# Second layer of a two-layer decoder: two attention passes per batch in a loop, against one woven block

## The chip, the cores and the metric

The kernel runs on one core of one Trainium2 chip. The metric is the device time of one execution in microseconds (us). The engines are TensorE (PE, with its weight loads PEld), VectorE (DVE), ScalarE (ACT), GpSimd (POOL) and SyncE (SP), which here issues most of the transfers.

## The reference, cut to what matters

Two layers work on x of 4 batches x 512 tokens x 512 features; the change lies in the second one, whose two attentions are these (layer norms and residual adds stand around each):

```python
# L1_attn: polynomial attention, 16 heads of 32 features, degree 4, causal
q, k, v = jnp.split(x @ w_qkv, 3, axis=-1)
q, k = layernorm(apply_rope(q)), layernorm(apply_rope(k))   # per head
a = jnp.tril(jnp.einsum('bhnd,bhmd->bhnm', q, k) ** 4)
x = _layernorm(x + (a / a.sum(-1, keepdims=True) @ v) @ w_out)
# L1_xattn: softmax attention, 16 heads of x over 4 key/value heads of ctx, causal
q, k = rope(rms_norm(x)), rope(rms_norm(ctx))
attn = softmax(where(causal, q @ k.T * scale, -1e30))
x = _layernorm(x + (attn @ ctx) @ w_out.T)
```

The softmax pass of a batch needs the finished rows of its polynomial pass. Different batches are independent of each other.

## The kernel before, in words

The program has three parts, one after the other: the first layer (`first_layer`, L1393 on), the second layer (`second_layer`, L1470 on) and a mixture of experts (`mixture`). Tiles are 128 rows (P); a batch is NT = 4 blocks of 128 tokens, and KC = 4 chunks of 128 features.

**First layer.** One block. Each engine's instructions are written by two generators (`mix_*` for batch b+1, `ffn_*` for batch b), each of which yields a planned time before every piece; `weave` merges them by planned time and so fixes the order on each engine ahead of the run. The planned times set the order and nothing else: what an instruction waits for are semaphores.

**Second layer.** A block of its own loads the weights and constants (L1493 to L1507: x3T of batch 0, w_qkv, w_oatt, w_oxatt and seven small tensors, all from SP, waited for together). Then a hardware loop over the 4 batches (`nc.Fori`) runs `polynomial_pass`, a block that clears the semaphores (`again`), `softmax_pass`, and `again`. A block begins when every engine has left the one before.

`polynomial_pass` has all eight PSUM banks. Rows stage: for each of 4 token blocks, PE projects q and k (L814, 8 matmuls, banks 0 to 3, two sets) and v (banks 4, 5); DVE rotates (L960 to L963, `rotate`), POOL adds (L936), DVE and POOL take out the mean per head (L968, L939), ACT squares (L894), DVE sums (L975), ACT makes the inverse root (L896, L899), DVE scales (L981), and PE turns the rows (L836, banks 6, 7). Steps stage: 32 steps n (4 groups of 4 heads, 2 pairs of heads, 4 key blocks i), each 512 - 128 i queries wide. PE scores two heads (L875) into banks 2(n%2) and 2(n%2)+1, ACT squares both into the tile sq (L928), POOL masks the diagonal (L945), DVE squares again (L998), and PE weighs (`weigh`, L863): v and a tile of ones, 32 columns each, two heads per step, into numerator and denominator banks (4, 5 or 6, 7 by turns of the group). `attended` (L128, L131) divides in four pieces per group on DVE. Then the output projection (L105, `project_attended`), the residual and the norm (L1008, `norm_rows`).

`softmax_pass` has all eight banks too. Head: per token block root mean squares on ACT (L1142 to L1149), norm and rotation on DVE (L1237 to L1229), adds on POOL, a repeat of k on ACT (L1156), turns on PE (L1063, L1068). Steps: 32 steps n (8 pairs of heads, 4 query blocks, 128 (j+1) keys wide). PE scores two heads (L1082) plus a causal term (L1085) into banks 2(n%2) and 2(n%2)+1; DVE takes the row maximum (L1250); ACT takes the two exponentials (L1180); PE turns them (`turn`, L1097), first head into bank 4, second into bank 5; DVE keeps the first (L1257), ACT the second (L1187); once per pair PE weighs (L1112) into banks 6 and 7; per group of four heads ACT inverts the denominator by logarithm and exponential (L1194, L1196) and DVE divides (L1264). Tail: projection, norm, turns, and stores of x5 and x5T (L1289, L1292).

So each score lies in one of two sets of banks by turns:

```python
last = nc.tensor.matmul(st.ps[:, 2 * (n % 2) + q, 0:S - i * P], ...   # L875
nc.tensor.matmul(st.ps[:, bank + q, 0:w], ...                          # L1082, bank = 2 * (n % 2)
st.ps[:, TURN_BANK + q, at * P:(at + 1) * P]                           # L1097, TURN_BANK = 4
```

## Time and profile before

| what | us |
|---|---|
| median of 3 runs (lowest to highest) | 2996.81 (2986.12 to 2998.99) |
| the profiled execution, its own time | 2993.94 |
| span of that execution, first to last instruction | 2992.4 |
| busy in the span: PE / DVE / ACT / POOL | 2660.6 / 1345.3 / 761.4 / 744.2 |
| mean granted clock of TensorE (1 is 2.4 GHz) | 0.903 |

The profiled execution is 2.9 us under the median. The time is 1.5 us more than the span. "Busy" of PE counts from a matmul's start to its modelled end, pipelined ones together; a half of the granted clock (0.5) is 1.2 GHz. A window row gives, for a stretch of the span, each engine's busy time, the mean granted clock and the busy share of the transfers.

### The profile page before, as it was taken

To read this page: it belongs to the slowest core of one execution; us is meant where nothing else is said; L and a number is where in the kernel's file an instruction comes from. 1 tells how busy PE (TensorE), PEld (TensorE's weight loads), DVE (VectorE), ACT (ScalarE), POOL (GpSimd) and SP (SyncE) were. 2 spreads that over 40 slices of the span, in tenths; PEclk is the share of its full clock that TensorE was granted. 3 is DMA by queue.
4 is the path that set the end of the run, shared out by engine and by line. 5 is a ranking of instruction groups with operands and counts; after the bars stand their busy time and mean duration, and the time that the engine had idled before them with its cause. 6 is when DMAs were issued, how large, how long until landed. Compare 5 with 4: busy or idle time off the path is not lost. (4 is left out here: it accounts for less than half of the span.)

```text
span 2992.4 us, 32223 instructions
## 1 busy us (share of the span) xinstructions
PE 2660.6 (89%) x9905; PEld 1219.1 (41%) x9906; DVE 1345.3 (45%) x2107; ACT 761.4 (25%) x1567; POOL 744.2 (25%) x789
## 2 busy tenths in 40 slices
PE   6779989989988697888988797979799899999987
PEld 2233443443444233433433343334344355555543
DVE  5738538539521355446534654465130122222237
ACT  1021231131121134423423352334100011111122
POOL 5416217227110211031003202210053022222245
PEclk7679989999989797989789889979899999999998
DMA  9000040040030200000010001000632156655446
GB/s 316 0 14 4 0 141 4 0 127 1 1 112 28 109 1 15 27 20 15 1 47 0 14 1 46 1 14 1 227 137 88 40 171 200 220 195 186 151 121 192
DMA packets 124357, 223.62 MB, mean 75 GB/s; under 512 B 10880, under 2 KB 63104, under 8 KB 124256
## 3 DMA queue, kind: packets, MB, share of 16 engines
q1 hardware_dynamic: 98656, 138.29, 14.1%
q0 software_dynamic: 25600, 83.91, 8.3%
q8 instruction: 72, 1.18, 0.2%
q14 instruction: 29, 0.24, 0.0%
HBM read 208.41 MB, written 88.08 MB: 99 GB/s over the span
## 5 line engine op out<-in xcount | busy, mean ns | idle before, releaser
L519 DVE TENSOR_TENSOR_SCAN h<-ps,u 128x512 f32<-128x512 f32 x256 | 302.9, 1213 | 56.5 <-POOL u L476 56.3
L476 POOL TENSOR_TENSOR u<-xpT,dbc 128x512 f32<-128x512 f32 x224 | 276.9, 1267 | 132.0 <-ACT dbc L430 131.3
L1973 PE MATMUL ps_expert<-w_gu,rowsT 128*128 x768 | 268.6, 494 | 4.9 <-DMA w_dn<-in_w_dn 4.9
L814 PE MATMUL ps<-w_qkv,x_inT 128*128 128x512 f32 x384 | 182.1, 632 | 52.7 <-PEq L1492 27.8
L1993 PE MATMUL ps_expert<-w_dn,hT_exp 96*128 x384 | 180.8, 593 | 0.6 <-DVE hT_exp L2032 0.6
L936 POOL TENSOR_TENSOR sq<-sq,r_rows 128x1024 f32<-128x1024 f32 x16 | 37.6, 2348 | 553.5 <-DVE r_rows L963 553.5
L1973 PEld LDWEIGHTS ps_expert<-w_gu,rowsT 128*128 128x128 f32 x768 | 139.7, 192 | 84.3 <-issue 7.8
L998 DVE TENSOR_TENSOR sq<-sq 128x1024 f32<-128x1024 f32 (+3 forms) x128 | 105.6, 835 | 137.0 <-POOL sq L945 137.0
L1250 DVE TENSOR_REDUCE nmx<-ps 128x2 f32<-128x256 f32 (+3 forms) x128 | 105.5, 824 | 114.6 <-PE ps L1085 113.4
L1180 ACT ACTIVATE pr<-ps,nmx 128x128 f32<-128x128 f32 (+3 forms) x256 | 120.7, 522 | 129.4 <-DVE nmx L1250 129.4
L2069 POOL DMA_DIRECT2D expert_out<-y_exp x96 | 52.3, 545 | 351.4 <-ACT y_exp L2047 345.0
L814 PEld LDWEIGHTS ps<-w_qkv,x_inT 128*128 128x128 f32 x384 | 77.3, 206 | 144.2 <-issue 144.2
L650 PE MATMUL ps<-xT,w_1a 128*128 128x512 f32 x256 | 132.2, 648 | 0.0
L928 ACT ACTIVATE sq<-ps 128x1024 f32<-128x1024 f32 (+3 forms) x128 | 89.6, 703 | 165.8 <-PE ps L875 165.6
L1082 PE MATMUL ps<-x_rowsT,qT 32*128 32x384 f32 (+3 forms) x512 | 127.4, 580 | 2.7 <-ACT qT L1163 2.7
L1097 PE MATMUL ps<-ident,pr 128*128 128x128 f32 x640 | 115.8, 307 | 13.9 <-ACT pT L1187 8.1
L2027 DVE TENSOR_TENSOR h_exp<-silu,ps_expert 128x192 f32<-128x192 f32 x96 | 34.0, 354 | 203.6 <-ACT silu L2053 203.6
L665 PE MATMUL ps<-w_0b,hT 128*128 128x512 f32 x256 | 122.8, 612 | 0.0
L945 POOL TENSOR_SCALAR_AFFINE_SELECT sq<-sq 128x256 f32<-128x256 f32 x128 | 59.6, 467 | 250.6 <-ACT sq L928 250.6
L650 PE MATMUL ps<-xT,w_0a 128*128 128x512 f32 x256 | 120.2, 600 | 0.0
L665 PE MATMUL ps<-w_1b,hT 128*128 128x512 f32 x256 | 118.9, 606 | 0.0
L353 PE MATMUL ps<-h,ones_at 128*32 128x512 f32 x512 | 82.1, 719 | 30.0 <-DVE h L519 30.0
(271 smaller groups left out, 4300.9 us busy)
## 6 DMA issues: line engine op xcount, KB each, us to landing
w_gu<-in_w_gu SPq DMA_DIRECT2D x96, 768.0 KB
w_dn<-in_w_dn SPq DMA_DIRECT2D x96, 384.0 KB
expert_rows<-zeros SPq DMA_DIRECT2D x4, 6144.0 KB, 25.8
rows<-expert_rows POOLq DMA_DIRECT2D x96, 256.0 KB, 3.1
expert_out<-y_exp POOLq DMA_DIRECT2D x96, 256.0 KB, 2.3
x_inT<-x3T SPq DMA_DIRECT2D x5, 1024.0 KB, 5.6
x_inT<-in_xT SPq DMA_DIRECT2D x4, 1024.0 KB, 5.8
x<-in_x SPq DMA_DIRECT2D x4, 1024.0 KB, 6.6
```

Source lines behind the costliest of these rows:

```text
L476: nc.gpsimd.tensor_tensor(A.u[:, i % RING, :], A.xpT[:, c, :], A.dbc[:, s % 2, :], ALU.mult).then_inc(sem["product"], 1)
L519: nc.vector.tensor_tensor_scan(A.h[:, i % HRING, :], decay_ps[:, c, s:s + 1].to_broadcast([P, S]), A.u[:, i % RING, :], 0.0, ALU.mult, ALU ...
L650: last = nc.tensor.matmul(st.ps[:, 4 + f % 2, :], up[:, k, f * P:(f + 1) * P], XT[:, k, :], start=(k == 0), stop=(k == KC - 1))
L665: last = nc.tensor.matmul(st.ps[:, 6 + j % 2, :], F.hT[:, f, j * P:(j + 1) * P], down[:, f, :], start=(f == 0), stop=(f == NF - 1))
L814: last = nc.tensor.matmul(st.ps[:, bank, :], st.xT_in[:, k, j * P:(j + 1) * P], st.w_qkv[:, k, n * E:(n + 1) * E], start=(k == 0), stop=(k ...
L998: nc.vector.tensor_tensor(part, part, part, ALU.mult).then_inc(sem["weighed"], 1)
L1082: nc.tensor.matmul(st.ps[:, bank + q, 0:w], qT[part, g, j * P:(j + 1) * P], kT[part, g, 0:w], start=True, stop=False, tile_position=(hh * ...
L1097: last = nc.tensor.transpose(st.ps[:, TURN_BANK + q, at * P:(at + 1) * P], pr[:, n % 2, q, i * P:(i + 1) * P], st.ident[:, :])
L1180: nc.scalar.activation(pr[:, n % 2, q, 0:w], st.ps[:, 2 * (n % 2) + q, 0:w], ACT.Exp, bias=nmx[:, n % 4, q:q + 1]).then_inc(sem["exped"], 1)
L1250: nc.vector.tensor_reduce(nmx[:, n % 4, :], st.ps[:, 2 * (n % 2):2 * (n % 2) + 2, 0:w], AX_X, ALU.max, negate=True).then_inc(sem["max_read ...
L1973: last = nc.tensor.matmul(ps[:, 2 + p, 0:2 * INNER], rowsT[:, p, k, :], w_gu[:, bass.ds(at, 1), k, :].rearrange("p a n -> p (a n)"), start ...
L1993: last = nc.tensor.matmul(ps[:, 6 + p, :], hT[:, p, c, :], w_dn[0:HALF_IN, bass.ds(at, 1), c, :].rearrange("p a n -> p (a n)"), start=(c = ...
```

## The change

The loop, the clearing blocks and the load block go. The second layer becomes one block in which, on every engine, `poly_*` (polynomial attention of batch b+1) and `soft_*` (softmax attention of batch b) are written by generators and merged by `weave`, with a planned period of 175 per batch. Batch 0's polynomial pass stands alone at the front, batch 3's softmax pass alone at the end. Semaphores count on over the batches (`poly_nth`, `soft_nth`).

- **PSUM.** poly has banks 0 to 3: q, k, v in 0, 1, 2 and both turns in bank 3; in the steps every score goes to banks 0 and 1, numerators to 2, denominators to 3. soft has banks 4 to 7: every score to 4 and 5, both turns to bank 6, numerator and denominator to the two halves of bank 7. So `score` waits for the square (poly: `squared` n) or exponentials (soft: `exped` 2n) of the step just before, and the second head's turn waits for the keep of the first (`kept_0`).
- **Steps.** poly's masking, second square and weighing go by 16 macro steps m of four heads (POOL on 4 x 128 columns, DVE on up to 2048, PE four heads beside each other); scores and first squares stay at two heads. DVE's reciprocals go: ACT inverts a group's whole denominator (Ln, Exp of 128x512), DVE divides once per group. soft inverts and divides per pair of heads (64 partitions) in place of per four heads.
- **Loads.** In the first layer's last batches SP also loads w_oatt into w_in, x3T of batch 0, w_oxatt into w_o and w_qkv into `st.large` (the memory of the tiles h and u), each behind a wait for the last reader. The second layer's block loads the seven small tensors; ACT and DVE wait for them, PE's first projection for a signal that SP gives after issuing them.

The diff, cut to its core:

```diff
+                    yield base + MixPlan.row(0)
+                    sp.wait_ge(mixed["xp_psum"], mix_nth("xp_psum", NB - 1, KC))
+                    sp.dma_start(st.w_oatt[:, :, :], weights(T["w_oatt"])).then_inc(st.loaded["next"], 16)
+                    sp.dma_start(st.xT_in[:, :, :], T["x3T"][0].rearrange("(k p) t -> p k t", p=P)
+                                 ).then_inc(st.loaded["next"], 16)
+                    sp.wait_ge(mixed["out_psum"], mix_nth("out_psum", NB - 1, NT))
+                    sp.dma_start(st.w_oxatt[:, :, :], weights(T["w_oxatt"])).then_inc(st.loaded["next"], 16)
+                    yield base + PERIOD
+                    sp.wait_ge(mixed["x_ready"], mix_nth("x_ready", NB - 1, 2 * NT))
+                    sp.dma_start(st.w_qkv[:, :, :], weights(T["w_qkv"])).then_inc(st.loaded["next"], 16)
...
+SECOND_PERIOD = 175.0
...
+class PolyPlan:
+
+    rows = staticmethod(lambda j: 16.5 * j)
+    step = staticmethod(lambda m: 74.5 + 4.3 * m)
+    early = 142.3
+    out = 147.0
+    final = staticmethod(lambda j: 154.0 + 2 * j)
...
+    def project_rows_of(j, n, time):
+        for k in range(KC):
+            yield base + time + 0.86 * k
+            if k == 0 and n == 0:
+                if j:
+                    pe.wait_ge(sem["qk_rotated"], nth("qk_rotated", b, 3 * j))
+                else:
+                    pe.wait_ge(sem["xT_loaded"], nth("xT_loaded", b, 16))
+                    if b:
+                        pe.wait_ge(sem["row_ready"], nth("row_ready", b - 1, NT))
+            if k == 0 and n == 2 and j:
+                pe.wait_ge(sem["v_ready"], nth("v_ready", b, j))
+            last = nc.tensor.matmul(st.ps[:, n, :], st.xT_in[:, k, j * P:(j + 1) * P],
+                                    st.w_qkv[:, k, n * E:(n + 1) * E], start=(k == 0), stop=(k == KC - 1))
...
+    def score(m, pair):
+        g, i = m // NT, m % NT
+        n = 2 * m + pair
+        if n == 0:
+            pe.wait_ge(sem["qk_rotated"], nth("qk_rotated", b, 3 * NT))
+            pe.wait_ge(sem["q_kept"], nth("q_kept", b, NT))
+            pe.wait_ge(sem["k_kept"], nth("k_kept", b, NT))
+        else:
+            pe.wait_ge(sem["squared"], nth("squared", b, n))
+        for q in range(2):
+            part = slice((2 * pair + q) * HD, (2 * pair + q + 1) * HD)
+            last = nc.tensor.matmul(st.ps[:, q, 0:S - i * P], A.kT[part, g, i * P:(i + 1) * P], A.qT[part, g, i * P:S],
+                                    start=True, stop=True, tile_position=((2 * pair + q) * HD, 0))
+        last.then_inc(sem["qk_psum"], 1)
...
+    def weigh(m):
+        g, i = m // NT, m % NT
+        w = S - i * P
+        pe.wait_ge(sem["weighed"], nth("weighed", b, m + 1))
+        if i == 0 and g:
+            pe.wait_ge(sem["o_ready"], nth("o_ready", b, g))
+        for bank in (2, 3):
+            for hh in range(HG):
+                head = g * HG + hh
+                weights = A.v[:, i, head * HD:(head + 1) * HD] if bank == 2 else st.ones[:, 0:HD]
+                last = nc.tensor.matmul(st.ps[hh * HD:(hh + 1) * HD, bank, i * P:S], weights,
+                                        A.sq[:, m % 2, hh, 0:w], start=(i == 0), stop=(i == NT - 1),
+                                        tile_position=(0, hh * HD))
...
+    for m in range(MACRO):
+        yield base + M.step(m)
+        score(m, 0)
+        yield base + M.step(m) + 1.9
+        score(m, 1)
+        if m:
+            yield base + M.step(m) + 2.5
+            weigh(m - 1)
...
+class SoftPlan:
+
+    head = staticmethod(lambda j: 5.0 * j)
+    step = staticmethod(lambda n: 24.0 + 15.4 * (n // NT) + (0.0, 2.6, 6.0, 10.2)[n % NT])
+    out = staticmethod(lambda j, k: 150.0 + 2.4 * j + 0.86 * k if k < KC - 1 else 158.4 + 0.4 * j)
+    final = staticmethod(lambda j: 161.5 + 2 * j)
...
+            pe.wait_ge(sem["exped"], nth("exped", b, 2 * n))
+        for q in range(2):
+            hh = 2 * (pair % 2) + q
+            part = slice(hh * HD, (hh + 1) * HD)
+            nc.tensor.matmul(st.ps[:, 4 + q, 0:w], A.qT[part, g, j * P:(j + 1) * P], A.kT[part, g, 0:w],
...
+    def turn(n, q):
+        j = n % NT
+        pe.wait_ge(sem["exped"], nth("exped", b, 2 * n + q + 1))
+        if q == 0 and n:
+            pe.wait_ge(sem["kept_1"], nth("kept_1", b, n))
+        if q == 1:
+            pe.wait_ge(sem["kept_0"], nth("kept_0", b, n + 1))
...
+    def weigh(pair, i):
+        g = pair // 2
+        if i == 0:
+            pe.wait_ge(sem["kept_0"], nth("kept_0", b, NT * (pair + 1)))
+            pe.wait_ge(sem["kept_1"], nth("kept_1", b, NT * (pair + 1)))
+            if pair:
+                pe.wait_ge(sem["o_ready"], nth("o_ready", b, pair))
+        for what in range(2):
+            weights = ctx[:, i, g * HD:(g + 1) * HD] if what == 0 else st.ones[:, 0:HD]
+            for q in range(2):
+                at = ((2 * (pair % 2) + q) * HD + what * P // 2) % P
+                last = nc.tensor.matmul(st.ps[at:at + HD, 7, i * P:S], weights, keys_of(A, pair, q, i),
+                                        start=(i == 0), stop=(i == NT - 1), tile_position=(0, at))
...
+    def invert(pair):
+        half = P // 2 * (1 - pair % 2)
+        act.wait_ge(sem["pv_done"], nth("pv_done", b, pair + 1))
+        if pair:
+            act.wait_ge(sem["o_ready"], nth("o_ready", b, pair))
+        rden = A.rden[half:half + P // 2, :]
+        nc.scalar.activation(rden, st.ps[half:half + P // 2, 7, :], ACT.Ln).then_inc(sem["den_log"], 1)
+        act.wait_ge(sem["den_log"], nth("den_log", b, pair + 1))
+        nc.scalar.activation(rden, rden, ACT.Exp, scale=-1.0).then_inc(sem["den_ready"], 1)
...
-        with nc.Fori(0, NB) as b:
-            def again():
-                with nc.Block() as block:
-                    clear(nc, sem, block)
-            polynomial_pass(nc, st, sem, T, b)
-            again()
-            softmax_pass(nc, st, sem, T, b)
-            again()
...
+            @block.tensor
+            def _(pe):
+                weave(joined(poly_tensor(nc, st, poly, pe, b) for b in range(NB)),
+                      joined(soft_tensor(nc, st, soft, pe, b) for b in range(NB)))
...
+        st.large = sb("large", [P, HRING + RING, S])
+        st.w_qkv = st.large.rearrange("p a d -> p (a d)").rearrange("p (k n) -> p k n", k=KC)
+        st.w_oatt, st.w_oxatt = st.w_in, st.w_o
```

**PE, step sections.** Before, a stretch of the polynomial steps with its waits (sq are the squared scores), then of the softmax steps (pr are exponentials, pT their turned copies):

```order
L875 MATMUL ps<-qT,kT 128x256 [waits squared]
L875 MATMUL ps<-qT,kT 128x256
L863 MATMUL ps<-sq,v 32x512 [waits weighed]
L863 MATMUL ps<-sq,v 32x512
L863 MATMUL ps<-sq,ones 32x512 x2
L875 MATMUL ps<-qT,kT 128x128 [waits squared]
```

```order
L1097 MATMUL ps<-ident,pr 128x128 [waits kept_0,exped]
L1097 MATMUL ps<-ident,pr 128x128
L1097 MATMUL ps<-ident,pr 128x128 [waits kept_1,exped]
L1097 MATMUL ps<-ident,pr 128x128
L1082 MATMUL ps<-x_rowsT,qT 128x512 [waits exped]
L1082 MATMUL ps<-x_rowsT,qT 128x512
L1085 MATMUL ps<-causal_b,ident_b 128x128 x2
```

Now the same section of the first woven period (L1249 soft's score, L963 poly's score, L1264 soft's turns of both heads, L977 poly's weighing):

```order
L1249 MATMUL ps<-soft_kT,soft_qT 128x384 x2
L1252 MATMUL ps<-causal_b,ident_b 128x128 x2
L963 MATMUL ps<-poly_qT,poly_kT 128x512 x2
L1264 MATMUL ps<-ident,pr 128x128 x4
L963 MATMUL ps<-poly_qT,poly_kT 128x512 x2
L977 MATMUL ps<-sq,v 32x128 x4
L977 MATMUL ps<-sq,ones 32x128 x4
L1249 MATMUL ps<-soft_kT,soft_qT 128x512 x2
L1252 MATMUL ps<-causal_b,ident_b 128x128 x2
L963 MATMUL ps<-poly_qT,poly_kT 128x384 x2
L1264 MATMUL ps<-ident,pr 128x128 x6
L963 MATMUL ps<-poly_qT,poly_kT 128x384 x2
```

The two passes alternate instruction by instruction, and a weighing is four matmuls wide where it was two; the turns of both heads stand side by side (x4, x6), with the wait for `kept_0` in their middle.

**DVE, the same section.** Before, in the polynomial steps; now, in the first woven period:

```order
L998 TENSOR_TENSOR sq<-sq 128x1024 [waits masked]
L998 TENSOR_TENSOR sq<-sq 128x2x384 [waits masked]
L998 TENSOR_TENSOR sq<-sq 128x2x256 [waits masked]
L128 RECIPROCAL rden<-ps 128x128 [waits pv_done]
L131 TENSOR_TENSOR qT<-ps,rden 128x128 [waits den_ready]
```

```order
L1476 COPY pT<-ps 128x3x128 [waits soft_turned_0]
L1140 TENSOR_TENSOR sq<-sq 128x4x384 [waits poly_masked]
L1469 TENSOR_REDUCE nmx<-ps 128x2 [waits soft_exped,soft_qk_psum]
L1476 COPY pT<-ps 128x4x128 [waits soft_turned_0]
L1140 TENSOR_TENSOR sq<-sq 128x4x256 [waits poly_masked]
```

The reciprocals are gone, poly's square (L1140) is of four heads, and soft's row maximum (L1469) and keep (L1476) stand between two of poly's squares in one queue.

## Rows read from the trace of the kernel before

**Rows 1.** Windows by stage: us, busy of PE, PEld, DVE, ACT, POOL; clock, DMA share, GB/s.
```profile
995.30:1052.30 57.00, 50.64 (x128) 23.73 (x128) 24.58 (x28) 15.26 (x25) 19.56 (x8) 0.89 0.07 23
1052.30:1117.00 64.70, 63.16 (x368) 21.58 (x368) 39.02 (x55) 22.40 (x32) 14.90 (x32) 0.95 0.00 1
1131.00:1158.70 27.70, 10.35 (x38) 6.25 (x36) 19.64 (x41) 14.52 (x41) 8.53 (x8) 0.61 0.13 39
1158.70:1244.00 85.30, 81.78 (x574) 41.12 (x575) 43.93 (x69) 43.99 (x101) 0.00 (x0) 0.83 0.00 1
1244.00:1274.40 30.40, 19.13 (x85) 9.11 (x83) 10.07 (x19) 7.04 (x16) 0.00 (x0) 0.88 0.19 70
1274.40:1551.60 277.20, 236.97 (x1233) 107.36 (x1233) 146.09 (x228) 102.99 (x218) 42.99 (x48) 0.87 0.05 17
```

**Rows 2.** Timeline from the first layer's last store to the second layer's first matmul.
```profile
968.17 0.37 SPq L761 DMA_DIRECT2D x3T<-xT  x1
...
976.54 7.03 SPq L1499 DMA_DIRECT2D head_ln<-in_head_ln  x1
...
987.48 0.60 SPq L1499 DMA_DIRECT2D causal<-in_causal  x1
...
995.33 2.04 PE L814 MATMUL ps<-w_qkv,x_inT 128*128 128x512 f32 x2 [27.82 <-PEq L1492]
```

**Rows 3.** The second layer's last store: one line's instructions, first and last start.
```profile
L1292 SPq DMA_DIRECT2D x5T<-x_rowsT x4: 389/389/393, 1266.8 to 2099.7; - x4
```

**Rows 4.** Timeline of PE: an output projection.
```profile
1247.48 14.00 PE L105 MATMUL ps<-w_oxatt,qT 128*128 128x512 f32 x32
```

**Rows 5.** Timeline of PE: one cycle of four polynomial steps.
```profile
1062.79 1.13 PE L875 MATMUL ps<-qT,kT 32*128 32x512 f32 x4
...
1066.87 1.05 PE L863 MATMUL ps<-sq,v 128*32 128x512 f32 x4
...
1068.71 0.49 PE L875 MATMUL ps<-qT,kT 32*128 32x128 f32 x4
...
1070.55 1.13 PE L875 MATMUL ps<-qT,kT 32*128 32x512 f32 x4
```

**Rows 6.** Timeline of PE in the first layer: four 32-column matmuls beside each other.
```profile
461.63 1.06 PE L353 MATMUL ps<-h,ones_at 128*32 128x512 f32 x8
462.63 1.12 PE L334 MATMUL ps<-delta,ident 16*128 16x512 f32 x2
```

**Rows 7.** Timeline of the softmax steps: one pair's cycle, and the widest step's maximum and exponentials.
```profile
1197.44 1.13 PE L1082 MATMUL ps<-x_rowsT,qT 32*128 32x512 f32 x4
...
1206.51 1.13 PE L1082 MATMUL ps<-x_rowsT,qT 32*128 32x512 f32 x4
...
1207.89 1.22 DVE L1250 TENSOR_REDUCE nmx<-ps 128x2 f32<-128x1024 f32 x1 [0.92 <-PE ps L1085]
1209.15 1.26 ACT L1180 ACTIVATE pr<-ps,nmx 128x512 f32<-128x512 f32 x2 [1.16 <-DVE nmx L1250]
1210.66 0.56 DVE L1257 COPY pT<-ps 128x384 f32<-128x384 f32 x1 [1.55 <-PE ps L1097]
```

**Rows 8.** Windows: two periods of the first layer's weave.
```profile
380.00:570.00 190.00, 181.98 (x526) 72.51 (x526) 107.16 (x123) 43.49 (x85) 84.18 (x68) 0.94 0.19 57
570.00:760.00 190.00, 181.98 (x535) 73.39 (x534) 118.13 (x151) 47.97 (x99) 82.45 (x67) 0.96 0.16 50
```

**Rows 9.** Timeline of the rows stage: block 0's rotation, and its turns.
```profile
1005.17 1.22 DVE L960 TENSOR_TENSOR sq<-ps,cos 128x1024 f32<-128x1024 f32 x1 [39.19 <-PE ps L814]
...
1006.91 0.68 DVE L963 TENSOR_TENSOR r_rows<-ps,sin 128x512 f32<-128x512 f32 x1
...
1019.54 1.09 PE L836 MATMUL ps<-ident,r_rows 128*128 128x128 f32 x8 [0.67 <-DVE r_rows L981]
```

**Rows 10.** Timeline of the polynomial steps: the square of a 512-wide score.
```profile
1063.97 1.02 ACT L928 ACTIVATE sq<-ps 128x1024 f32<-128x1024 f32 x1 [2.86 <-PE ps L875]
```

**Rows 11.** Windows, five us in the softmax steps: busy times, the clock.
```profile
1175.00:1180.00 5.00, 5.00 (x22) 1.47 (x24) 2.34 (x3) 2.05 (x5) 0.00 (x0) 0.50 0.01 3
```

More of the change, by code:

```diff
@@ L38 @@
     pass
-def run_pass(nc, body):
-    with nc.Block() as block:
-        body(block)
 def load_log_exp(nc):
@@ new lines, in poly_gpsimd @@
+def poly_gpsimd(nc, st, sem, pool, b):
+    base, nth, A, M = SECOND_PERIOD * b, poly_nth, st.poly, PolyPlan
+    for j in range(NT):
+        mine, rest = A.turned[j % 2], A.other[j % 2]
+        yield base + M.rows(j) + 10.8
+        pool.wait_ge(sem["qk_rotated"], nth("qk_rotated", b, 3 * j + 3))
+        nc.gpsimd.tensor_tensor(mine, mine, rest, ALU.add).then_inc(sem["qk_rope"], 1)
+        yield base + M.rows(j) + 15.2
+        pool.wait_ge(sem["qk_rope"], nth("qk_rope", b, j + 1))
+        pool.wait_ge(sem["qk_mean"], nth("qk_mean", b, j + 1))
+        nc.gpsimd.tensor_tensor(by_head(rest, NH2), by_head(mine, NH2),
+                                A.hmean[:, :].unsqueeze(2).to_broadcast([P, NH2, HD]), ALU.add
+                                ).then_inc(sem["qk_centred"], 1)
+    for m in range(MACRO):
+        yield base + M.step(m) + 2.5
+        pool.wait_ge(sem["squared"], nth("squared", b, 2 * m + 2))
+        diag = A.sq[:, m % 2, :, 0:P]
+        nc.gpsimd.affine_select(out=diag, in_=diag, compare_op=ALU.is_ge, fill=0.0, base=0,
+                                pattern=[[0, HG], [1, P]], channel_multiplier=-1).then_inc(sem["masked"], 1)
@@ new lines, in soft_gpsimd @@
+def soft_gpsimd(nc, st, sem, pool, b):
+    base, nth, A, M = SECOND_PERIOD * (b + 1), soft_nth, st.soft, SoftPlan
+    for j in range(NT):
+        p = j % 2
+        yield base + M.head(j) + 2.5
+        pool.wait_ge(sem["k_turned"], nth("k_turned", b, 3 * j + 3))
+        nc.gpsimd.tensor_tensor(A.kn[p], A.kt1[p], A.kt2[p], ALU.add).then_inc(sem["k_rope"], 1)
+        yield base + M.head(j) + 3.5
+        pool.wait_ge(sem["q_turned"], nth("q_turned", b, 3 * j + 3))
+        if j >= 2:
+            pool.wait_ge(sem["q_psum"], nth("q_psum", b, j - 1))
+        nc.gpsimd.tensor_tensor(A.qr[p], A.t1[p], A.t2[p], ALU.add).then_inc(sem["q_rope"], 1)
@@ L1518, in _ @@
             def _(sp):
-                sp.wait_ge(sem["rows_stored"], 32 + 32 * NB)
-        with nc.Block() as block:
-            @block.sync
-            def _(sp):
-                sp.sem_clear(lasting)
+                nums = sorted(h.num for h in everything)
+                assert nums == list(range(nums[0], nums[0] + len(nums))), nums
+                sp.sem_clear(range(nums[0], nums[-1] + 1))
 def layers(nc, T):
```

1039 lines of the change are left out of this document (496 added, 543 removed).

## Prediction

> **What bounds the kernel now.** I read the busy times of the whole span first: PE is busy for 2660.6 of 2992.4 us, twice as long as any other engine. That is an average over three parts, so I cut the second layer into windows next. One batch is a period of 277.2 us [rows 1], and the reader is to compare PE's busy time with each stage's length. In the polynomial steps PE is busy for 63.16 of 64.7 us at clock 0.95, in the softmax steps for 81.78 of 85.3 at 0.83, in the rows stage for 50.64 of 57.0. In the softmax head it is busy for 10.35 of 27.7 at clock 0.61, and there DVE has 19.64. So PE bounds the steps, a chain through DVE, POOL and ACT bounds the rows (12.0 us from a rotation's end to the turns [rows 9]), DVE the head, and 40 us of the period are without PE. The clock shows the rest: right after the head the softmax steps run at 0.50, the lower level of 1.2 GHz, with PE busy for 5.00 of 5 us [rows 11], so the idle head is paid twice. The timeline between the layers gives the start: the first layer's last store is issued at 968.17, and PE's first projection starts at 995.33 after 27.82 idle, behind the loads of its own block: of the seven small tensors the first is issued at 976.54, the last at 987.48 [rows 2]. The last store of the layer is at 2099.7 [rows 3]. Last, the first layer shows what a weave gives on this chip: PE busy for 181.98 of 190 us (96%) at clock 0.94 and 0.96 [rows 8].
>
> Of the new layer three things must be priced: the time T_w of a woven period (there are three), T_p of batch 0's polynomial pass alone, and T_s of batch 3's softmax pass alone.
>
> **PE's work in a woven period, at full clock.** Projections: 96 instructions at 14.00/32 = 0.44 [rows 4], 42. Output projections: two at 14.0, 28. Turns: 8 in 1.09 [rows 9] per block, so 4.4 for poly's rows, 4.4 for soft's head and 2.2 for poly's finished rows, 11. Polynomial steps: a cycle of four takes 7.76 [rows 5], so 32 take 62. The weighing of two heads, 512 wide, takes 1068.71 - 1066.87 = 1.84 there, so four heads cost 3.68. Four column tiles beside each other took 1.00 for one bank in the first layer [rows 6], two banks 2.0. The mean width is 0.625 of 512, so 16 macro steps save 16 x 1.68 x 0.625 = 17, and 45 are left. Softmax steps: 8 pairs at 9.07 [rows 7] are 72.6, and the stage's busy time by its clock is 81.78 x 0.83 = 67.9 [rows 1]; I take 71. The sum is 197 us. Before, the same period held 236.97 busy at 0.87, or 206, and the saved 17 less is 189: the terms agree within 8 us.
>
> **What lies beside it.** The reciprocals on DVE go; DVE falls from 146.09 to about 130 per period. ACT gets poly's logarithms and exponentials and twice soft's, a few us on 102.99. Both would be near half of T_w, so I price them at nothing: PE covers them. If PE waited in every step, each would be on the path, which is the second rival's case.
>
> **What PE waits for in the weave.** (1) Soft's head: 19.64 us of DVE, with about 6 of poly's rows chain in between, against some 21 us of PE (two blocks of projections), so about 6 uncovered. (2) Single banks. Poly's next score waits for the square, which starts 1.18 after its score's start and takes 1.02 [rows 10]: 2.2 per half macro step. In the order some 4.2 of soft's pairs lie beside poly's 16 macro steps: 45 + 4.2 x 8.9 (71/8) = 82 us of PE's work, 86 at clock 0.95, so 5.4 per macro step against 4.4 of such waits. Soft's next score waits for the exponentials: from score (1206.51) to their end (1209.15 + 1.26) 3.9 us [rows 7], while poly's scores and weighing fill. Neither is certain to be covered, but each pass's wait lies beside the other's work. (3) Soft's second turn waits for the keep of the first, and where nothing stands between them PE waits for a hand-over to DVE, a keep of 0.56 [rows 7], and back, about 0.9. In the order that holds for 9 of some 20 pairs of turns in the steps section: 8 us. Bounds for (2) and (3) together: below 0, above 5 us in each of 8 pairs, 40, if neither pass fills the other's gap. I take 8, rounded down to 7 with the narrow ones, nearest to the lower end, because the first layer's weave, which has such hand-overs too, lost 8 us of 190 [rows 8].
>
> Clock: 0.95 from rows 8, not 0.87, because the idle stretches go. 197/0.95 = 207, with 6 and 7 **T_w = 220 us**.
>
> A page speaks against this. The Trainium skill, "Perfetto Trace Analysis", section Optimization Strategy, says that the same gap repeated on the engine that should be saturated can mean that PSUM lacks room for the next tile. By it the time would be the 2946 us of the second rival below, in place of 2850. No row can show it here: the trace of before, where scores had two sets, has 63.16 of 64.7 busy in the polynomial steps [rows 1].
>
> **T_p.** Rows: from the first projection (995.33) to block 0's rotation's end (1007.59) 12.3 [rows 2, 9]. Then four chains of 12.0 and three rotations of 1007.59 - 1005.17 = 2.4 between them, since DVE's queue has the next rotation behind the last scaling, and 1.1 of turns: 68.6. Steps: at 2.2 for each of 32 halves 70, at widths scaled 0.625 and with a fixed hand-over 51; the stage before took 64.7 [rows 1], I take 64. The end: the 14 us between 1117.0 and 1131.0 [rows 1] and 5 for the last group's inverse and divide. **T_p = 151.** **T_s.** Head 27.7 as before. Steps: between 85.3 as before and 32 x 3.9 = 125 if each waits in full; narrow steps have shorter exponentials but the same hand-overs, so I take 115. Tail: last store 1266.8 [rows 3] less 1244.0 [rows 1], 23. **T_s = 166.**
>
> **Start.** The loads of the weights go into the first layer, where the transfers are busy for 0.16 to 0.19 of the time [rows 8]; each waits for a last reader, and I price them at nothing, hidden under its last period. SP then issues the seven small tensors at 0.60 each [rows 2] after about 974 (968.17 and the end of the first layer's block, an estimate), and signals PE: the first matmul starts at 979 in place of 995.3. The constants land near 988 as now [rows 2]; DVE needs them only after 9.8 us of projections (995.33 to 1005.17), so that is covered. If a prefetch were late, the start would be 995 again, 16 us more.
>
> **The sum.** 979 + 151 + 3 x 220 + 166 = 1956, against 2099.7: a gain of 144 us. The mixture of experts is untouched. The profiled execution's 2993.94 (1.5 over its span, 2.9 under the median of the runs) less 144 is **2850 us**.
>
> **The rivals.** *A weave with no waits*: PE's 197 at clock 0.98, T_w = 200, T_p = 146, T_s = 150. 979 + 146 + 600 + 150 = 1875, 225 less, **2769 us**. For it: the first layer's 96%, and DVE and ACT at half load. Against it: the pairs of turns with nothing between, and two chains in one DVE queue.
>
> *Lockstep*: each single bank leaves 5 us per pair of heads uncovered, because instructions of both passes stand in fixed order and one's wait holds the other. T_w = 207 + 6 + 40, about 252; 979 + 151 + 756 + 166 = 2052, 48 less, **2946 us**. For it: soft's 3.9 us chain against about 4 us of work between two of its scores. Against it: DVE and ACT have room.
>
> *Slower*: the waits leave PE idle so often in the steps section that its clock stays at 1.2 GHz there, as it was at 1175 with PE busy throughout [rows 11]. The section's 82 us then take 164 in place of 86: T_w = 298, 979 + 151 + 894 + 166 = 2190, 90 more, **3084 us**. It decides from T_w = (2099.7 - 979 - 151 - 166)/3 = 268 on, which is 134 us in that section, a mean clock of 0.61. For it: the clock of the head, 0.61, and of rows 11. Against it: the first layer's weave never fell below 0.94 over a period.
>
> *The change doesn't do what it says*: the four-wide weighing does not overlap four ways on PE, 17 us in each of four batches: 2850 + 68 = **2918 us**. Rows 6 speaks against it.
>
> **The numbers.** Forecast 0.50, no waits 0.25, lockstep 0.17, slower 0.06, no overlap 0.02. A measurement of this kernel can tell about 0.5%, 15 us, from no change. Lockstep at a few us more (T_w of 263 to 268) is the only way into that band, 0.03 of its 0.17; faster holds 0.91. The range runs from 2755, some 14 under the no-waits case (the unknown waits at their lower end and T_s at 150), to 2955, 9 over lockstep; outside lie the slow case and the tails of the others, under 0.2.
>
> **What would show each step.** Right: in windows from one x3T or x5T store to the next, a period near 220 with PE busy for over 90% at a clock of 0.9 or more; the first projection (L916) at about 979, with prefetches done before the first layer's last store; the four-head weighing (L977) x8 in about 1.0 per bank; gaps on PE before the second turn (L1264) ended by DVE's keep (L1476), under 1 us, some 9 per period; the last x5T store near 1956. Wrong: gaps of 1 us or more before most scores (L963, L1249), ended by ACT's squares or exponentials, would be lockstep; a clock near 0.5 in the middle of a period would be the slow rival; L977 at 0.92 per pair of heads would be the missing overlap; a first matmul at 995 a late prefetch. Should DVE or ACT be busy for over 85% of a period, I would have mistaken the bound itself.

## The result and the profile after

The changed kernel takes 3089.42 us (median of 4 runs, 3087.01 to 3102.01) against 2997.9 of the kernel before: a ratio of 1.031, 95% interval 1.0279 to 1.0342. It is slower by some 92 us where 144 us less were forecast, and outside the range. The profiled execution took 3087.01 us with a span of 3085.5.

The last store of the second layer tells that the whole loss lies in that layer (one line's instructions, first and last start); before, it stood at 2099.7 [rows 3]:

```profile
L1514 SPq DMA_DIRECT2D x5T<-soft_kT x4: 359/360/360, 1420.1 to 2190.6; - x4
```

Windows of the changed kernel, with the columns of rows 1: the polynomial pass alone, then a woven period between two stores in three pieces (rows, steps, end), the softmax pass alone, and the woven period as one row:

```profile
977.80:1130.30 152.50, 120.61 (x544) 47.41 (x545) 57.38 (x61) 45.09 (x73) 27.18 (x24) 0.84 0.06 18
1706.79:1812.00 105.21, 87.04 (x378) 39.98 (x376) 58.76 (x89) 46.19 (x105) 25.54 (x16) 0.89 0.09 29
1812.00:1947.00 135.00, 109.26 (x738) 43.54 (x734) 51.63 (x60) 55.09 (x102) 10.15 (x16) 0.75 0.00 1
1947.00:1993.48 46.48, 37.13 (x124) 17.41 (x120) 17.79 (x35) 9.21 (x26) 0.00 (x0) 0.87 0.02 9
1993.48:2190.57 197.09, 141.12 (x688) 67.42 (x688) 66.88 (x120) 68.92 (x160) 8.45 (x8) 0.63 0.03 10
1706.79:1993.48 286.69, 233.43 (x1232) 100.92 (x1230) 128.18 (x184) 110.49 (x233) 35.69 (x32) 0.82 0.04 13
```

The reader is to see three things. The two passes alone, with their four banks, take 152.5 + 197.1 = 350 us, where one batch took 277.2 with eight [rows 1]; woven they take 287. PE's work is what was counted: 233.43 us at clock 0.82 are 191 at full clock (197 forecast), 109.26 x 0.75 = 82 of it in the steps section (82 forecast). But 53 us of the period are without PE (286.69 - 233.43; 13 forecast), and the clock is 0.82, not 0.95.

What PE waited for in that period (engine, line, releaser: us, times, longest):

```profile
PE ps L1264 <- DVE pT L1476: 29.4, 22, 4.2
PE ps L143 <- DVE x L109: 7.8, 3, 6.1
PE ps L963 <- ACT sq L1054: 4.4, 5, 1.7
PE ps L1226 <- ACT pT L1350: 3.6, 2, 3.4
```

More than half of it is the second turn's wait for the keep of the first. The longest kind, cut from the timeline of all engines:

```profile
1531.50 0.96 DVE L1469 TENSOR_REDUCE nmx<-ps 128x2 f32<-128x768 f32 x1 [8.41 <-PE ps L1252]
...
1532.45 0.44 PE L1264 MATMUL ps<-ident,pr 128*128 128x128 f32 x2
1532.57 1.02 ACT L1054 ACTIVATE sq<-ps 128x1024 f32<-128x1024 f32 x1 [3.94 <-PE ps L963]
...
1533.66 0.63 POOL L1095 TENSOR_SCALAR_AFFINE_SELECT sq<-sq 128x512 f32<-128x512 f32 x1 [22.75 <-ACT sq L1054]
1534.33 2.29 DVE L1140 TENSOR_TENSOR sq<-sq 128x2048 f32<-128x2048 f32 x1 [1.87 <-POOL sq L1095]
1536.54 0.42 DVE L1476 COPY pT<-ps 128x256 f32<-128x256 f32 x1
...
1537.10 0.66 PE L1264 MATMUL ps<-ident,pr 128*128 128x128 f32 x2 [4.21 <-DVE pT L1476]
```

PE has turned the first head by 1532.9. The keep is a copy of 0.42 us, but DVE's queue has poly's square of four heads ahead of it (2.29 us), and that waits for POOL, which waits for ACT. PE stands for 4.21 us with both passes' work queued behind the turn. By the timelines the keep starts 0.5 us or more after PE's wait has begun in eight of the 22 places, behind a maximum, a square, a division or the rows' statistics on DVE; these eight are 20.5 us of the 29.4. The other 14 take 0.6 us on average.

### The profile page after: what moved, and what is told of

Its sections match the earlier page's. It is cut to its first block and busy times, and to the rows that moved or that the text cites. A ratio compares the mean times of both kernels' runs of the same rounds, so it can differ in the third digit from the quotient of the medians.

```text
span 3085.5 us, 31789 instructions
## 1 busy us (share of the span) xinstructions
PE 2673.9 (87%) x9905; PEld 1207.4 (39%) x9906; DVE 1272.0 (41%) x1931; ACT 793.9 (26%) x1623; POOL 713.8 (23%) x725
## 5 line engine op out<-in xcount | busy, mean ns | idle before, releaser
L453 DVE TENSOR_TENSOR_SCAN large<-ps,large 128x512 f32<-128x512 f32 x256 | 303.0, 1214 | 56.5 <-POOL large L410 56.3
L410 POOL TENSOR_TENSOR large<-xpT,dbc 128x512 f32<-128x512 f32 x224 | 277.0, 1267 | 132.0 <-ACT dbc L364 131.2
L1264 PE MATMUL ps<-ident,pr 128*128 128x128 f32 x640 | 148.8, 342 | 132.6 <-DVE pT L1476 125.9
L1469 DVE TENSOR_REDUCE nmx<-ps 128x2 f32<-128x256 f32 (+3 forms) x128 | 105.3, 822 | 259.0 <-PE ps L1252 258.8
L916 PE MATMUL ps<-large,x_inT 128*128 128x512 f32 x384 | 192.7, 635 | 10.5 <-SPq L1574 9.7
L1140 DVE TENSOR_TENSOR sq<-sq 128x2048 f32<-128x2048 f32 (+1 forms) x64 | 95.5, 1492 | 183.9 <-POOL sq L1095 183.9
L1264 PEld LDWEIGHTS ps<-ident,pr 128*128 128x128 f32 x640 | 88.7, 173 | 203.2 <-issue 152.5
L963 PE MATMUL ps<-poly_qT,poly_kT 32*128 32x128 f32 (+3 forms) x512 | 137.4, 620 | 29.5 <-ACT sq L1054 28.2
L1095 POOL TENSOR_SCALAR_AFFINE_SELECT sq<-sq 128x512 f32<-128x512 f32 x64 | 40.6, 634 | 473.0 <-ACT sq L1054 473.0
L1249 PE MATMUL ps<-soft_kT,soft_qT 32*128 32x384 f32 (+3 forms) x512 | 129.3, 588 | 7.8 <-ACT pr L1380 6.9
L2138 ACT ACTIVATE silu<-ps_expert 128x192 f32<-128x192 f32 x96 | 31.7, 330 | 300.3 <-PE ps_expert L2058 300.3
```

The costliest lines, as they stand in the source:

```text
L410: nc.gpsimd.tensor_tensor(A.u[:, i % RING, :], A.xpT[:, c, :], A.dbc[:, s % 2, :], ALU.mult).then_inc(sem["product"], 1)
L453: nc.vector.tensor_tensor_scan(A.h[:, i % HRING, :], decay_ps[:, c, s:s + 1].to_broadcast([P, S]), A.u[:, i % RING, :], 0.0, ALU.mult, ALU ...
L916: last = nc.tensor.matmul(st.ps[:, n, :], st.xT_in[:, k, j * P:(j + 1) * P], st.w_qkv[:, k, n * E:(n + 1) * E], start=(k == 0), stop=(k == ...
L963: last = nc.tensor.matmul(st.ps[:, q, 0:S - i * P], A.kT[part, g, i * P:(i + 1) * P], A.qT[part, g, i * P:S], start=True, stop=True, tile_ ...
L1249: nc.tensor.matmul(st.ps[:, 4 + q, 0:w], A.qT[part, g, j * P:(j + 1) * P], A.kT[part, g, 0:w], start=True, stop=False, tile_position=(hh * ...
L1264: last = nc.tensor.transpose(st.ps[:, 6, at * P:(at + 1) * P], A.pr[:, n % 2, q, i * P:(i + 1) * P], st.ident[:, :])
```

## The experiments

Theory "banks": with one set of banks per pass PE must wait for another engine in every step, and its idle time also takes the clock. Rival "queue order": the banks would do, but instructions that are not ready stand ahead of others on DVE and PE. Rival "clock": PE falls to 1.2 GHz for other reasons and the waits matter little. Each ratio is against the kernel before on the same chip; its medians there were 2997.6 to 3003.1 us.

| run | us | ratio, 95% interval |
|---|---|---|
| the change | 3089.42 | 1.0279 to 1.0342 |
| e1: square later on DVE | 3085.31 | 1.0266 to 1.0308 |
| e2: second turn later on PE | 3048.52 | 1.0145 to 1.0186 |
| e3: last pass with two sets | 3050.56 | 1.0144 to 1.0195 |
| e4: unwoven, eight banks | 3069.53 | 1.0210 to 1.0253 |
| e5: e4 reordered | 2921.93 | 0.9707 to 0.9757 |
| e6: e1, e2 and later divisions | 3046.81 | 1.0127 to 1.0175 |
| e7: both turns side by side | 3036.53 | 1.0099 to 1.0142 |
| e8: e6 and e7 | 3002.32 | 0.9995 to 1.0021 |
| e9: e5 with single sets | 3251.88 | 1.0811 to 1.0862 |
| e10: e5 with added matmuls | 2889.66 | 0.9605 to 0.9650 |
| e11: e5, rows beside head | 2884.53 | 0.9593 to 0.9643 |
| e12: e8 and e3 | 2967.53 | 0.9861 to 0.9899 |

**e1, poly's square later on DVE.**

```diff
-        yield base + M.step(m) + 2.6
+        if m and m % NT == 0:
+            yield base + M.step(m) + 3.2
+            divide(m // NT - 1)
+        yield base + M.step(m) + 4.4
         dve.wait_ge(sem["masked"], nth("masked", b, m + 1))
...
-        if m and m % NT == 0:
-            yield base + M.step(m) + 3.2
-            divide(m // NT - 1)
```

> DVE's order alone changes: in the plan poly's second square (L1140) stands 1.8 us later, so that soft's maximum and keep are queued ahead of it. Theory 'queue': PE waits for the keep (126 us over the layer) mostly because the keep stands behind a square that is not ready or takes 2.3 us; then these waits fall below 80 us and the time by 40 to 60, to about 3040 us. Theory 'banks': a single bank for both turns costs a hand-over to DVE and back in every step whatever is queued; the wait for the keep stays above 110 us or moves to poly's weighing, and the time stays within 15 us of 3089.

4 us less, and the waits for the keep fall only from 126 to 121 us (101 times, where 98 were). The queue jam of the timeline above is real, but moving that square frees next to nothing. With it poly's division came to stand ahead of the square. A period (1704.56 to 1988.11) still has 23 such waits, 27.1 us, and the longest, 4.4 us, lies behind that division, the square and a maximum. "Queue order", as this one step of it, falls.

**e2, the second turn later on PE.**

```diff
-        yield base + M.step(n + 1) + 1.4
+        yield base + M.step(n + 1) + 2.5
         turn(n, 1)
...
-        yield base + M.step(n + 1) + 1.9
+        yield base + M.step(n + 1) + 2.9
         keep(n)
```

> PE's order changes: the second head's turn is planned 1.1 us later, so that poly's score or weighing stands between the two turns of a step (ACT's keep is planned 1.0 later). Theory 'banks, uncovered': the hand-over is there, but work of the other pass covers it if it stands between; waits for the keep fall from 126 to about 60 us (the last pass, alone, keeps its own) and the time by 40 to 70, to about 3035. Theory 'queue': the keep is late by what stands ahead of it on DVE, so the waits fall only to about 100 and the time by 10 to 25. If the wait only moves to the next turn (bank 6 is then free later), the time stays within 10 us of 3089.

41 us less. In a woven period PE now waits 13 times for the keep, 23.6 us, not 22 times and 29.4; the period is 273 us, the last pass, which has nothing to put between, 197 as before. The time is what theory 'banks, uncovered' gave, but not by its way: over the layer the waits fell from 126 to 108 us, which is nearer to theory 'queue'. Of the 13 us that a period became shorter 4 are idle time (53.3 to 49.6) and 10 are busy time, at a clock of 0.86 in place of 0.82, which neither theory had.

**e3, the last pass with two sets.** Score banks 4, 5 and 0, 1 by turns, head 0 turned into bank 6, head 1 into bank 2, for batch 3 only:

```diff
+def score_bank(b, n):
+    return 4 * ((n + 1) % 2) if two(b) else 4
...
+def turn_bank(b, q):
+    return 2 if two(b) and q else 6
...
```

> Only the last batch's softmax pass, which stands alone at the end, gets two sets of score banks and a bank for each turn again (poly's banks 0 to 3 are free then). It takes 197 us now (1993.5 to 2190.6), at a clock of 0.63. Theory 'banks': it falls to 140 to 150 us, the time by 50, to about 3040, with a clock of 0.75 or more and no wait for the keep. Theory 'clock': the low clock comes from the idle head and stays, the pass falls to 175 to 185 us only, about 3070.

39 us less, 37 of them in that pass (window of the pass, columns as above; 197.09 at 0.63 in the change):

```profile
1992.86:2153.01 160.15, 124.20 (x688) 61.76 (x688) 66.28 (x120) 66.72 (x160) 8.44 (x8) 0.72 0.03 12
```

Between what the two theories gave: the banks are worth 37 us in one pass, yet it stays 24 over what such a pass took before (27.7 + 85.3 + 23, by [rows 1, 3]). Something besides banks was left, which e5 names.

**e4, unwoven with eight banks.** The batches' passes follow each other on every engine, and what e3 gave one pass all passes get, and poly two sets too:

```diff
-    base, nth, A, M = SECOND_PERIOD * (b + 1), soft_nth, st.soft, SoftPlan
+    base, nth, A, M = SECOND_PERIOD * b + SOFT_AFTER, soft_nth, st.soft, SoftPlan
...
-            last = nc.tensor.matmul(st.ps[:, q, 0:S - i * P], A.kT[part, g, i * P:(i + 1) * P], A.qT[part, g, i * P:S],
+            last = nc.tensor.matmul(st.ps[:, 4 * pair + q, 0:S - i * P], A.kT[part, g, i * P:(i + 1) * P], A.qT[part, g, i * P:S],
```

> The block without barriers, the prefetch and the four-wide weighing stay; the weave goes (softmax pass of a batch after its polynomial pass, the next batch's rows behind the last one's tail), and each pass has all eight banks: two sets for scores, two for sums, a bank for each turn. Theory 'banks': polynomial passes of 125 to 135 and softmax passes of 130 to 140 us, some 255 to 265 per batch, the layer ends near 2030 in place of 2190 and the time is 2900 to 2950, faster than the kernel before. Theory 'the weave gains what it should, and something else is slow' (prefetch, the single block, inverses on ACT): passes stay at 150 and 195, 345 per batch, and the time is above 3200.

Neither: 3069.53. The polynomial passes took what was expected (126 us), the softmax passes some 160 to 173. The timeline of one softmax cycle shows why:

```profile
1191.89 0.63 ACT L1414 ACTIVATE soft_rden<-soft_rden 64x512 f32<-64x512 f32 x1
...
1192.55 0.68 DVE L1499 TENSOR_TENSOR soft_qT<-ps,soft_rden 64x512 f32<-64x512 f32 x1 [2.34 <-ACT soft_rden L1414]
1193.16 1.20 DVE L1485 TENSOR_REDUCE nmx<-ps 128x2 f32<-128x1024 f32 x1
...
1194.39 1.26 ACT L1396 ACTIVATE pr<-ps,nmx 128x512 f32<-128x512 f32 x2 [1.88 <-DVE nmx L1485]
...
1195.14 2.14 PE L1280 MATMUL ps<-ident,pr 128*128 128x128 f32 x8 [2.60 <-ACT pr L1396]
```

The scores for the widest maximum have been ready since 1190.6. DVE waits 2.34 us for ACT's inverse to divide a finished pair, with the maximum queued behind; so the exponentials are late, and PE idles for 2.60. Such an order came with the change (inverse and division once per pair, early in the next); in the woven kernel it is the 80 us that DVE waits for ACT ahead of L1483.

**e5, the same, reordered.** Weighing behind the widest score, inverse two steps later, division one more:

```diff
-        if n % NT == 0 and n:
+        if n % NT == 2 and n > NT:
             for i in range(NT):
...
-        if n % NT == 1 and n > NT:
+        if n % NT == 3 and n > NT:
             invert(n // NT - 1)
...
-        if n % NT == 1 and n > NT:
+        if n % NT == 0 and n > NT:
             divide(n // NT - 2)
```

> The unwoven kernel with eight banks per pass, and one thing more: in the softmax pass PE weighs a pair behind the widest score of the next pair (it stood ahead of the second score's turns and delayed the score behind it), ACT's inverse of a pair follows two steps later than before, DVE's division another step later, so that DVE's next maximum does not stand behind a division that waits for ACT (90 us of such waits in the run before). Theory 'banks and order': the softmax pass falls from 169 to 130 to 140 us, the time by 100 to 150, to about 2930, faster than the kernel before. Theory 'the clock alone': the head leaves PE at 1.2 GHz whatever the order, the pass stays above 155 us, the time above 3020.

As expected, 148 us under e4 and 79 under the kernel before. Weighing, inverse and division moved together, so the run does not tell what each is worth. A batch's passes (windows, polynomial and softmax):

```profile
1252.54:1379.14 126.60, 97.70 (x523) 38.26 (x521) 55.12 (x58) 41.34 (x70) 27.37 (x24) 0.87 0.07 24
1379.14:1511.89 132.75, 115.33 (x710) 59.77 (x711) 71.32 (x127) 68.10 (x162) 10.18 (x9) 0.83 0.04 12
```

**e6, three changes of order in the woven kernel** (e1, e2, and DVE's division one step later).

```diff
-        if n % NT == 1 and n > NT:
+        if n % NT == 2 and n > NT:
             yield base + M.step(n + 1) + 2.2
             divide(n // NT - 1)
```

> The woven kernel with three changes of order together: the second turn 1.1 us later on PE (which alone gave 41 us), poly's second square 1.8 us later on DVE (which alone gave 4), and DVE's division of a pair one step later, so that no keep or maximum stands behind a division that waits for ACT (80 us of DVE's waits). If order is what costs, the waits for the keep fall to 50 us over the layer and the time to about 3010; if the hand-over with a single bank costs whatever is queued, the time stays within 15 us of the 3049 of the turns apart.

A miss: 2 us from e2, where some 40 were expected if order is what costs, though the waits do fall, from 108 to 73 us over the layer. In the same period of e2 and e6 (first e2, then e6):

```profile
1682.10:1955.36 273.26, 223.70 (x1232) 99.36 (x1230) 128.14 (x184) 109.93 (x233) 35.68 (x32) 0.86 0.04 13
```

```profile
1682.92:1955.73 272.81, 235.37 (x1232) 102.73 (x1230) 128.05 (x184) 110.21 (x233) 35.69 (x32) 0.83 0.04 13
```

PE idles for 37 us where it idled for 50, but is busy 12 us longer for the same 1232 instructions, at 0.83 and not 0.86. The busy time took back what the order gave. Why the clock fell with less idle time I cannot say from these rows. Against the change the period has 16 us less idle time and 2 us more busy time.

**e7, turns side by side.** In steps of one and two key blocks both heads fit in bank 6; DVE keeps when both are turned, and ACT after DVE:

```diff
-        if q == 1:
+        if q == 1 and j >= 2:
             pe.wait_ge(sem["kept_0"], nth("kept_0", b, n + 1))
...
+            if q == 1 and j < 2:
+                at += 2
```

> Order as in the changed kernel, but in the steps of one and two key blocks (half of them) both heads are turned into the two halves of bank 6 without a wait between; DVE keeps the first when both are there, ACT the second after it. Theory 'banks': the wait between the turns goes in half of the steps, in which most of it lay, PE's wait for the keep falls from 126 to about 50 us, part of it comes back ahead of the next step's turn, and the time falls by 30 to 60, to about 3045. If the wait only moves: within 10 us of 3089.

53 us less, half of the steps still waiting. The last pass fell from 197 to 183, and a period from 287 to 273:

```profile
1682.56:1955.78 273.22, 222.99 (x1232) 98.32 (x1230) 128.63 (x184) 110.05 (x233) 35.70 (x32) 0.85 0.04 13
```

PE's wait for the keep fell over the layer from 126 to 75.5 us, where 50 were expected, and its wait for poly's squares ahead of a score rose from 12.6 to 34.7. As in e2, most of what a period gained is busy time (10 us), not idle time (3 us).

**e8, e6 and e7 together.**

> The two runs before together: order on PE and DVE, and both turns side by side in the narrow steps. If the two act on different waits, the gains add and the time is 2960 to 3000, about as the kernel before; if they remove the same wait, it is that of the better one, 3010 to 3040.

3002.32, no difference from the kernel before that can be measured. The period:

```profile
1660.59:1921.28 260.69, 225.22 (x1232) 99.59 (x1230) 128.59 (x184) 110.51 (x233) 35.70 (x32) 0.85 0.04 14
```

35 us idle, and the wait for the keep is down to 5.8 us in 5 times. Even so it is 40 us over the forecast 220, 18 of it in busy time (225 at a clock of 0.85, against 207 at 0.95) and 22 in idle time.

**e9, unwoven with single sets.** e5's order, the change's banks. Only the switch of the softmax scores and turns is shown; poly's scores and sums and soft's sums go back to the change's banks with it:

```diff
-def two(b):
-    return True
+def two(b):
+    return False
```

> The unwoven kernel in the better order (2922 us), with the changed kernel's banks: four for each pass, one set for scores, one bank for both turns, one set for sums, although the other pass is not there. Its distance from 2922 is the price of the single sets with no weave; its distance from the woven kernel of the best order (3002) is what the weave gives back. Theory 'banks': the passes take 145 to 150 and 175 to 185 us in place of 127 and 133, some 65 us per batch, and the time is 3150 to 3200. Rival, 'order was nearly all of it': within 60 us of 2922.

More than expected: 3251.88. The passes beside those of e5:

```profile
1322.57:1472.23 149.66, 120.71 (x523) 45.88 (x521) 55.32 (x58) 43.44 (x70) 25.69 (x24) 0.76 0.06 21
1472.23:1667.46 195.23, 144.83 (x710) 64.83 (x711) 71.51 (x127) 70.08 (x162) 10.19 (x9) 0.71 0.03 8
```

So the single sets cost 330 us (3251.88 - 2921.93, 82 per batch) when nothing covers them, 85 us per batch in these rows: 33 of idle time ((344.9 - 265.5) - (259.4 - 213.0)) and 52 in which PE is busy for longer at a lower clock. The woven kernel of e8 lies 250 us under e9 (3251.88 - 3002.32), the change 162. These two hold more than the weave: the order within a pass is another in both, and e8's narrow steps turn two heads without a wait. This is the core of the result.

**e10, the unwoven kernel with PE filled.** 24 matmuls per batch are added that no one reads, in banks that are free there; nothing is left out. The 18 of the softmax head are shown, six more stand ahead of the last turns of the rows:

```diff
+            for n in range(6):
+                nc.tensor.matmul(st.ps[:, 7, :], st.ident[:, :], st.w_oxatt[:, n % KC, :], start=True, stop=True)
...
+        for n in range(3):
+            nc.tensor.matmul(st.ps[:, j, :], st.ident[:, :], st.w_oxatt[:, n, :], start=True, stop=True)
```

> The unwoven kernel in the better order (2922 us) with added matmuls that no one reads: in each softmax head 18 (6 ahead of the first turns, 3 behind each block's turns), in each rows stage 6 ahead of the last turns, 512 wide, 21 us per batch at full clock, where PE waits now and the clock then stands at 0.5 to 0.7. Theory 'the clock follows PE's idle time': the clock in the steps behind them rises from 0.83 to 0.95 or more, and though work is added the time falls by 40 to 90, to about 2860. Theory 'the clock has other reasons': the added work delays the turns, the clock stays, and the time rises by 10 to 60.

32 us less although 21 us of work per batch were added. Softmax pass of batch 0: head, first 17 us of steps, the other steps (first e5, then e10):

```profile
1116.74:1143.00 26.26, 12.89 (x51) 8.16 (x52) 16.81 (x39) 14.71 (x43) 8.44 (x8) 0.58 0.15 50
1143.00:1160.00 17.00, 17.00 (x72) 8.16 (x76) 7.50 (x11) 7.44 (x17) 0.00 (x0) 0.50 0.01 1
1160.00:1232.00 72.00, 68.72 (x539) 34.52 (x532) 36.94 (x58) 41.57 (x91) 0.00 (x0) 0.94 0.00 1
```

```profile
1117.39:1143.00 25.61, 22.88 (x84) 11.15 (x82) 17.17 (x39) 13.96 (x41) 8.45 (x8) 0.93 0.15 51
1143.00:1160.00 17.00, 15.88 (x124) 8.33 (x120) 10.04 (x16) 10.89 (x26) 0.00 (x0) 1.00 0.01 1
1160.00:1222.00 62.00, 58.73 (x483) 30.09 (x482) 34.37 (x54) 38.67 (x85) 0.00 (x0) 1.00 0.00 1
```

With PE busy for 22.88 of 25.61 us in the head, the steps behind it run at 1.00, not 0.50, and finish 124 PE instructions in the 17 us that held 72. In the unwoven kernel the clock rose where PE's idle time was filled; "clock for other reasons" falls there. No run fills PE in the woven kernel.

**e11, rows of batch b+1 beside the head of batch b.** Two stages of chains are woven, in banks 0 to 3 and 4 to 7, and the steps keep all eight:

```diff
+        late = 149.5 if b else 0.0
-    step = staticmethod(lambda m: 74.5 + 4.3 * m)
+        self.step = lambda m: 74.5 + late + 4.3 * m
...
+            elif b:
+                pe.wait_ge(soft["xt_ready"], soft_nth("xt_ready", b - 1, NT))
```

> The unwoven kernel in the better order, but the rows stage of batch b+1 (banks 0 to 3) stands beside the softmax head of batch b (banks 4 to 7), so that two stages that wait for chains lie beside each other, and every steps stage keeps all eight banks. Rows 62 and head 26 us take some 70 together: 15 to 20 us less in each of three batches, and the steps start at a higher clock, up to 10 more: 2922 falls to 2840 to 2880. If DVE (25 + 20 us) or the shared queues stretch both, the gain is under 20 us.

2884.53, the fastest of all, 4 us over what was expected. A period is 247 us (stores at 1291.50 and 1538.87).

**e12, the best woven kernel of those that ran.**

> The woven kernel of the best order and of turns side by side (3002 us), and the last softmax pass, alone, with two sets of score banks and a bank for each turn. That pass takes 182 us there; with the sets alone it took 160 in another run. If the two add: 20 to 40 us less, 2965 to 2980, some 25 us under the kernel before, and still 60 or more over the unwoven 2922 and 2885. If the pass is bound by its order of weighing and inverses, the sets give under 10 us.

2967.53, as expected: the weave can be made faster than the kernel before, by 1.2%, and stays 83 us over e11, which weaves only what does not compete for banks. The gain over e8 lies in the last pass, which is not woven (145.7 us, 182.6 in e8). No run has e5's order of weighing and inverse in the woven kernel, so a better weave is not ruled out.

Of the three theories "banks" and "queue order" both hold, and they are not rivals: the banks were worth 330 us in one and the same order (e9 against e5), the order 148 us with the same eight banks (e5 against e4). With single sets that order is worth little: the softmax pass took 195 us in e9, and 197 alone in the change. "Clock" falls for the unwoven kernel and stays open for the woven one.

## Why the prediction was wrong, by its own steps

The last store came 235 us later than forecast (2190.6 against 1956): 203 of them lie in the three periods (863.2 us against 660), 31 in T_s.

- **Start and passes alone.** PE started at 977.84 (979 forecast); the start gained 17.5 us by the prefetch and the single block. T_p was 152.5 (151), but by luck: its rows took 63.0 us (68.6), its steps 74.7 (64, with an upper bound of 70), its end 14.8 (19). T_s was 197 (166). Its head took 20.5 (27.7) and its tail 18.6 (23), but its steps 158, where 115 were taken between 85.3 and 125. PE waits 37.1 us for the keep in them, which the bound of 125 had left out; with two sets of banks e3 took 37 from the pass. The three parts of T_p and the steps of T_s:

```profile
977.84:1040.84 63.00, 48.52 (x129) 22.52 (x129) 24.79 (x28) 16.50 (x27) 17.03 (x8) 0.91 0.14 43
1040.84:1115.50 74.66, 58.15 (x385) 18.92 (x385) 25.68 (x19) 25.86 (x38) 10.15 (x16) 0.76 0.00 1
1115.50:1130.30 14.80, 13.95 (x35) 5.97 (x33) 6.91 (x14) 2.72 (x8) 0.00 (x0) 1.00 0.00 0
2014.02:2172.00 157.98, 116.41 (x609) 53.56 (x609) 44.33 (x71) 51.23 (x110) 0.00 (x0) 0.61 0.00 1
```

- **PE's work.** Right: 191 us at full clock (197). The four-wide weighing overlaps: two banks of 384 columns start 0.67 apart. At 512 columns they start 1.71 apart in all 16 such steps of the change, at a granted clock of 0.50; that is 0.86 at full clock, and e2 shows 0.86 where the clock was 1.00. Two heads took 0.92 per bank before. That rival is out.

```profile
1293.81 0.85 PE L977 MATMUL ps<-sq,v 128*32 128x384 f32 x8
1294.48 0.83 PE L977 MATMUL ps<-sq,ones 128*32 128x384 f32 x8
...
1829.47 1.94 PE L977 MATMUL ps<-sq,v 128*32 128x512 f32 x8
1831.18 1.93 PE L977 MATMUL ps<-sq,ones 128*32 128x512 f32 x8
```

- **What PE waits for: the step that failed.** I took 7 us for the single banks, between bounds of 0 and 40, nearest to the lower end, since the first layer's weave lost 8 of 190 [rows 8]. That row was the wrong neighbour: nothing in it shows a bank that two successive instructions of PE must share through a third engine. The wait for the keep alone measured 29.4, in 22 places of the period rather than 9, at 1.3 us each rather than 0.9. I had priced the plain hand-over (0.9; measured 0.6 on average) without what stands ahead of the keep on DVE. The sum also left out PE's wait for the norm on DVE ahead of the turns of finished rows (L143), 7.8 us. With the rest PE idles for 53 us, not 13: 40 us of the 67 that a period is too long (287 against 220).
- **The clock: the second step that failed.** 0.95 was taken from rows 8 "because the idle stretches go". They did not go, they became many short ones, and the clock was 0.82: 233 us of busy time in place of 207, 26 us of the 67. The measured work of 191 us would take 201 at 0.95, so the clock cost 32, and 6 came back because the work was less than forecast.
- **The rivals.** The time agrees with the *slower* rival's 3084, but its price was another: it had the steps section at 164 us with PE busy throughout at 0.50. The section took 135, right at its tipping point of 134, with 26 us idle and a clock of 0.75, and the other 18 us of the period's excess came from outside it (152 against 134). *Lockstep*, 40 us of uncovered waits, had the idle time nearly right (46 us in all) and no clock loss (its T_w was 252). Each held one half of what was measured; I had priced them as alternatives, and here both came.
- **The rule weighed against the trace.** The rule on repeated gaps of the Trainium skill, "Perfetto Trace Analysis", section Optimization Strategy, held here: the same gap ahead of L1264 comes 22 times a period. The Trainium skill, "Perfetto Trace Analysis", section Optimizing Tensor Performance, also says that independent matmul groups should rotate through different PSUM banks, so that the evacuation of one overlaps the next group. The runs agree, and put 82 us per batch on it here (e9 against e5).

Not settled: how much of a woven period's loss by the clock would go with which wait, and whether idle time causes it there. Against e2, e6 took 12 us of idle time away and the clock fell; against the change, e2 and e7 took 3 to 4 us away and it rose.

## What to carry to other kernels

Before two pipelines are woven, count what each has alone with the banks that the weave leaves it: here 350 us against 277 (345 against 259 in one and the same order, e9 and e5), and the weave had to win that back first. Weave the stages that wait for chains and need few banks (e11), and leave those that keep PE busy their two sets. Price a wait on a shared bank with everything that stands ahead of the releasing instruction in its queue, and an idle stretch of PE with the clock of the work behind it, as e10 shows it for the unwoven kernel.

## What the runs showed of the hardware

Idle time of PE in short pieces went with a lower clock, as the long idle head does: 26 us of idle time in 135 went with 0.75, and 13.4 in the 26.3 us of e5's head with 0.58. Within these 135 us the granted clock stands now at one level, now at the other, as two of their stretches show:

```profile
1842.00:1847.00 5.00, 4.46 (x57) 2.01 (x55) 1.16 (x3) 1.28 (x4) 0.64 (x1) 1.00 0.01 3
1857.00:1862.00 5.00, 4.01 (x15) 1.40 (x19) 0.84 (x2) 2.57 (x4) 0.63 (x1) 0.50 0.02 3
```

The Trainium skill, "TensorE: Matmul & The Clock Gate", section A second HAM failure mode, tells of a kernel that cycles through PSUM banks and idles briefly between groups, whose clock then swings between the two levels; these two stretches agree with that.

In e10 added matmuls, 21 us per batch, made the kernel 32 us faster. The idle time of a period does not order its mean clock: 53, 50, 50, 37 and 35 us of idle time (the change, e2, e7, e6, e8) went with 0.82, 0.86, 0.85, 0.83 and 0.85. That less idle time can go with a lower clock (e2 and e6) I had not expected, and no run here explains it.
